# Vision-transformer layer: the softmax shifts of a pair of heads turned by one transpose and spread by VectorE

**Profiler page.** How to read it: one execution, slowest core, us unless ns; L and a number is a source line. 1 busy time by engine, 2 the same in 40 slices (tenths; PEclk the granted TensorE clock), 3 DMA queues, 4 the chain that set the end, 5 groups by cost and what they waited for, 6 DMA issues and landing times.

```text
span 289.3 us, 4804 instructions; the slowest of 8 cores (280.9 to 289.3 us)
## 1 busy us (share of the span) xinstructions
PE 259.9 (90%) x1754; PEld 201.7 (70%) x1754; DVE 180.8 (62%) x447; ACT 115.8 (40%) x217; POOL 87.9 (30%) x132
## 2 busy tenths in 40 slices
PE   6597799986999995999999999999996987979794
PEld 6596667974677584488647676785753686979793
DVE  0958926168498583236527588675830299997872
ACT  1644214131254463123316455444655543415530
POOL 1663500020025812011615142132224071444441
PEclk9799689959599999575559999999998699999868
DMA  7980207999410569703043422022000000000031
GB/s 173 291 286 1 73 2 256 212 198 281 145 47 10 170 222 189 241 2 88 3 91 87 97 56 57 3 54 57 0 0 0 2 0 3 0 0 2 2 109 36
DMA packets 14252, 25.64 MB, mean 89 GB/s; under 512 B 2067, under 2 KB 5526, under 8 KB 14230
## 3 DMA queue, kind: packets, MB, share of 16 engines
q1 hardware_dynamic: 13942, 24.57, 31.9%
q10 hardware_dynamic: 288, 0.78, 1.0%
HBM read 14.85 MB, written 7.34 MB: 77 GB/s over the span
## 4 chain that ended last, share of the span: by engine, by line
PE 63%; DVE 16%; issue 6%; DMA 5%; ACT 4%; POOL 4%; SPq 1%; POOLq 0%; DVEq 0%; ACTq 0%
PE bank L1484 12%; PE bank L1552 10%; PE bank L1519 9%; PE bank L1570 8%; PE bank L1556 8%; PE bank L1533 6%; PE bank L1523 3%; PE bank L1790 3%; DMA oT<-in_L_tok_weighted_sum 2%; DVE qk L1089 2%; DVE qk L1357 2%; DMA x_in<-in_x 2%; DVE xn_next L1099 2%; PE bank L1504 2%; POOL prod L884 1%
## 5 line engine op out<-in xcount | busy, mean ns | idle before, releaser
L1281 DVE TENSOR_REDUCE row_max<-bank 128x1 f32<-128x384 f32 (+3 forms) x128 | 57.7, 484 | 33.2 <-PE bank L1523 32.1
L912 ACT ACTIVATE probs_room<-bank 128x512 f32<-128x512 f32 (+1 forms) x96 | 48.5, 525 | 48.9 <-PE bank L1556 48.4
L765 POOL TENSOR_SCALAR_AFFINE_SELECT probs_room<-probs_room 128x256 f32<-128x256 f32 x64 | 25.1, 416 | 93.8 <-ACT probs_room L912 93.8
L1552 PE MATMUL bank<-q_stack,k_stack 80*128 80x512 f32 (+3 forms) x128 | 51.4, 413 | 1.2 <-ACT probs_room L912 1.2
L1519 PE MATMUL bank<-k_stack,q_stack 80*128 80x384 f32 (+3 forms) x128 | 40.9, 367 | 4.6 <-issue 3.1
L1519 PEld LDWEIGHTS bank<-k_stack,q_stack 80*128 80x128 f32 x128 | 24.5, 210 | 11.3 <-issue 8.3
L1552 PEld LDWEIGHTS bank<-q_stack,k_stack 80*128 80x128 f32 x128 | 27.7, 216 | 3.6 <-issue 1.6
L1570 PE MATMUL bank<-probs_room,v 128*32 128x512 f32 (+3 forms) x256 | 24.9, 542 | 1.5 <-POOL probs_room L765 1.5
L1523 PE MATMUL bank<-causal_b,ident_b 128*128 128x128 bf16 (+1 forms) x96 | 25.7, 268 | 0.0
L1556 PE MATMUL bank<-q_cross,k_cross 66*128 66x512 f32 (+1 forms) x64 | 23.6, 369 | 0.0
L1745 PE MATMUL bank<-down_T,qk 128*128 128x256 f32 x128 | 18.9, 293 | 4.6 <-DVE qk L1089 4.6
(11 more groups left out here) (199 smaller groups left out, 500.9 us busy)
## 6 DMA issues: line engine op xcount, KB each, us to landing
qk_scratch<-qk SPq DMA_DIRECT2D x8, 512.0 KB, 5.0
x_in<-in_x SPq DMA_DIRECT2D x12, 256.0 KB, 7.2
q_stack<-qk_scratch SPq DMA_DIRECT2D x16, 192.0 KB, 3.6
k_stack<-qk_scratch SPq DMA_DIRECT2D x16, 192.0 KB, 4.1
qk_scratch<-qk SPq DMA_DIRECT2D x8, 256.0 KB, 5.4
probs_room<-in_x SPq DMA_DIRECT2D x4, 256.0 KB, 8.8
q_stack<-rope SPq DMA_DIRECT2D x8, 128.0 KB, 2.7
k_stack<-rope SPq DMA_DIRECT2D x8, 128.0 KB, 2.5
```

The lines of the kernel that those rows point to most:

```text
L765: ins = nc.gpsimd.affine_select(pair, pair, [[0, 2], [1, P]], ALU.is_ge, 0.0, base=0, channel_multiplier=-1)
L912: nc.scalar.activation(probs_T[:, at % P_RING, 512 * u:512 * u + n], of("sT", *head, u)[:, 0:n], ACT.Exp, scale=SCALE).then_inc(drained[ba ...
L1281: last = nc.vector.reduce_max(row_max[:, hd % 2, i:i + 1], of("s", k, hd, u)[:, c:c + P * (i + 1)], AX_X)
L1552: nc.tensor.matmul(dst[:, c:c + n], k_stack[0:ROWS, slot, keys], q_stack[0:ROWS, slot, j * P:T], start=j == tiles[0], stop=False, skip_gro ...
```

**Starting point.**

| what | before |
|---|---|
| median of 3 runs (lowest to highest) | 293.65 us (290.75 to 295.64) |
| profiled execution, its time | 291.43 us |
| its span, slowest core (fastest core) | 289.3 us (280.9 us) |
| mean granted TensorE clock of that core | 0.878 |
| TensorE busy | 259.9 us (90%) |
| VectorE busy | 180.8 us (62%) |
| ScalarE busy | 115.8 us (40%) |
| GpSimd busy | 87.9 us (30%) |

**Task.**

```python
h = jnp.einsum('bhid,oi,od->bho', x, weighted_sum, weight)
h = jnp.concatenate([cls_tok, h], axis=1)
h = h + attn(_layernorm(h))
h = h + ffn(h)
# attn: causal softmax attention, 16 heads
scores = jnp.einsum('bqhd,bkhd->bhqk', q, k)
scores = scores + jnp.einsum('bqr,bkr->bqk', q_rope, k_rope)[:, None]
scores = jnp.where(causal[None, None], -jnp.inf, scores / scale)
w = jax.nn.softmax(scores, axis=-1)
attn = jnp.einsum('bhqk,bkhd->bqhd', w, v) @ W_o
```

**Modification.**

`shift` now is a block of the constants' tile, ordered by pair, tile, head, so that a pair's eight columns (4 tiles by 2 heads) are adjacent. One transpose of 128 columns that contain them puts them on partitions 64 to 71 of a bank (the four matmuls before put two rows, 64 and 65, over 512 columns). VectorE multiplies these 8 rows of 128, repeated four times, by a pattern of ones (row (i, j) is one in tile i's columns only) and writes 8 rows of `q_cross` over 512 columns, where ScalarE copied 2 rows before. `k_cross` has ones in the four rows of its head. The transposed-score matmuls contract over 72 rows in place of 66. The transpose reads columns of later heads too, and so waits for one more head's shift than before.

```diff
-    CROSS = 2 * DR + 2
+    CROSS = 2 * DR + 2 * TT
...
-        shift = sb("shift", [P, TT, H], F32R)
+        shift = table("shifts").rearrange("p (m i j) -> p i m j", i=TT, j=2)
+        pick = sb("pick", [P, TT + 2])
...
 (ScalarE, attend)
-                        if pair_at(step):
-
-                            m = (step - 3) // 2
-                            if m >= 2:
-                                act.wait_ge(*full("sT", *head_at(2 * m - 3), 2))
-                            unit = ("m", *pair_at(step))
-                            act.wait_ge(*full(*unit))
-                            copy(q_cross[parts[unit[1]]["attend"]][2 * DR:CROSS, m % 2, :],
-                                 of(*unit)[2 * DR:CROSS, :]
-                                 ).then_inc(drained[bank_of[unit]], 1)
...
 (VectorE)
+                tile_of, head_in_pair = pick[2 * DR:CROSS, 0:TT], pick[2 * DR:CROSS, TT:TT + 2]
+                def pick_rows():
+                    square = ident[2 * DR:CROSS, 2 * DR:CROSS]
+                    nc.vector.tensor_reduce(tile_of, square.rearrange("p (i j) -> p i j", j=2), AX_X, ALU.add)
+                    link(nc.vector.tensor_reduce(head_in_pair, square.rearrange("p (i j) -> p j i", j=2),
+                                                 AX_X, ALU.add))
...
                         nc.vector.tensor_copy(
                             k_cross[image][2 * DR:CROSS, j, :],
-                            table("select")[2 * DR:CROSS, j:j + 1].broadcast_to([2, T])).then_inc(s_select, 1)
+                            head_in_pair[:, j:j + 1].broadcast_to([2 * TT, T])).then_inc(s_select, 1)
+                def shift_rows(step):
+                    k, m = pair_at(step)
+                    turned = ("m", k, m)
+                    if step >= 7:
+                        dve.wait_ge(*full("sT", *head_at(step - 6), 2))
+                    dve.wait_ge(*full(*turned))
+                    nc.vector.tensor_tensor(
+                        q_cross[parts[k]["attend"]][2 * DR:CROSS, m % 2, :].rearrange("p (i n) -> p i n", n=P),
+                        of(*turned)[2 * DR:CROSS, 0:P].unsqueeze(1).broadcast_to([2 * TT, TT, P]),
+                        tile_of.unsqueeze(2).broadcast_to([2 * TT, TT, P]),
+                        ALU.mult).then_inc(drained[bank_of[turned]], 1)
...
 (VectorE, attend, after the row maxima of each sub-step)
+                            if u == 1 and pair_at(step):
+                                shift_rows(step)
                             slot()
...
 (TensorE)
                 def shift_rows(k, m):
-                    pe.wait_ge(s_shift, H * na[k] + 2 * m + 2)
+                    pe.wait_ge(s_shift, min(H * na[k] + 2 * m + 3, H * len(attended)))
                     dst = claim("m", k, m)
-                    for i in range(TT):
-                        last = nc.tensor.matmul(dst[2 * DR:CROSS, i * P:i * P + P],
-                                                shift[:, i, 2 * m:2 * m + 2].bitcast(F32), ident,
-                                                start=True, stop=True)
-                    last.then_inc(filled[bank_of[("m", k, m)]], 1)
+                    first = at["shifts"][0] + 2 * TT * m - 2 * DR
+                    nc.tensor.transpose(dst[:, 0:P], const[:, first:first + P], ident
+                                        ).then_inc(filled[bank_of[("m", k, m)]], 1)
```

More of the change, by code:

```diff
@@ L19, in constant_layout @@
 def constant_layout(head_count, tokens):
-    widths = {"identity": P, "ones": P, "head_of": 2 * head_count, "causal": P, "fold": 64, "select": 2,
+    widths = {"identity": P, "shifts": head_count * tokens // P, "ones": P, "head_of": 2 * head_count, "causal": P, "fold": 64, "select": 2,
               "powers": 8, "rope": tokens}
@@ L1165, in cls @@
                     yield
+                    pick_rows()
                     select_rows(0)
@@ L1265, in p0_exponent @@
                     dve.wait_ge(s_shift, H * (na[k] + 1))
-                    nc.vector.tensor_tensor(denom[:, :, :], shift[:, :, :].bitcast(F32),
-                                            neg_s0[:, image, :, :], ALU.subtract).then_inc(s_p0_in, 1)
+                    nc.vector.tensor_tensor(
+                        denom[:, :, :].rearrange("p i (m j) -> p i m j", j=2), shift,
+                        neg_s0[:, image, :, :].rearrange("p i (m j) -> p i m j", j=2),
+                        ALU.subtract).then_inc(s_p0_in, 1)
                 def attend(k, image, slot):
@@ L1289, in attend @@
                                     nc.vector.scalar_tensor_tensor(
-                                        out=shift[:, :, hd], in0=row_max[:, hd % 2, :], scalar=-1.0,
+                                        out=shift[:, :, hd // 2, hd % 2].bitcast(F32R), in0=row_max[:, hd % 2, :], scalar=-1.0,
                                         in1=neg_s0[:, image, :, hd], op0=ALU.mult,
```

**Estimate beforehand.** The prediction took TensorE to set the pace in attention. It summed -12.5 us on TensorE and a 4.5 us charge for VectorE's products and the longer shift wait to -8 us: 285.5 us, range 279 to 292.

**Effect.** New time over old: 1.1105, so slower.

| | before | after |
|---|---|---|
| median | 292.62 us (5 runs, 288.63 to 295.64) | 323.57 us (5 runs, 322.3 to 324.36) |
| span of the slowest core, profiled | 289.3 us | 321.6 us |
| its mean granted TensorE clock | 0.878 | 0.781 |
| TensorE busy | 259.9 us | 275.0 us |
| VectorE busy | 180.8 us | 193.3 us |

The kernel is slower: ratio 1.1105, 95% interval 1.1025 to 1.1185. Ratios are taken only from runs in which neither die ran behind the other, so a ratio need not be the quotient of two medians; in the profiled execution of after one die did run a little behind (medians 318.5 and 313.1 us), by which its time differs from the runs without that by under 2 us.

What follows compares the result with a forecast made beforehand.

Steps and rivals of the forecast that it cites:

- TensorE would save 12.5 us: Attention on TensorE: one transpose replaces four shift matmuls per pair; 11.7 us at full clock, about 1 more at half clock.
- reckoned at 0.30 us as two records: TensorE, each pair: one transpose takes about 0.30 us, as four records of another took 0.60 us.
- The size of VectorE's product: VectorE in attention: 16 added products of 512 columns out of a bank, 0.69 us each, so 11 us.
- ScalarE loses 16 copies, of little worth: ScalarE in attention: 16 copies of 0.59 us go away, worth little since ScalarE waits for TensorE.
- the longer shift wait: TensorE ahead of the transpose: waits for one more head's shift; little or no wait expected, but no slack.
- I charge both with 4.5 us: VectorE's added products and the transpose's wait for one more head's shift: 4.5 us, 40% of the 11 us added.
- row maxima delayed by the product: VectorE where an image's front or back rides along: nearly full, so the product delays maxima that free the score banks.
- The gain of 8 us: Whole kernel: net -8 us, from -12.5 us on TensorE and a 4.5 us charge.
- The strongest case against the change: Each product wholly in TensorE's path, each longer shift wait 0.3 us more: +16 us against -12.5, ending at 297 us.

**Why the prediction was wrong.**

The kernel took 323.57 us, against 292.62 before; 285.5 was forecast, 279 to 292 as the range. The main cause: the operation that takes the pair's rows out of the bank moved from ScalarE into VectorE's queue, TensorE stands still for it for up to 2.3 us at a time (11.1 us in all on the slowest core), and with such waits its granted clock falls to 0.50 (for about 17 us after the longest one). With the old matmuls and only the copy moved to VectorE the kernel took 313.31 us. With the transpose but the rows spread by ScalarE it took 291.85 us. With VectorE's product put ahead of one row maximum in the changed kernel it took 309.58 us. With useless matmuls put into the five longest of the changed kernel's waits for the product it took 305.16 us, and with the same matmuls elsewhere 325.36 us.

Point by point:

- The forecast that TensorE would save 12.5 us held: the instructions that turn the shifts into rows fell from 19.1 to 5.4 us busy, by 13.7. The transpose had been reckoned at 0.30 us as two records, since four records in a row took 0.60 us. Those four records were four transposes: a transpose is one record, of 0.27 us at full clock here and 0.34 us in the mean, and back to back they overlap. Four transposes were taken for two, and an overlapped time for that of one alone: two errors that offset each other, so this price came out right by luck.
- The size of VectorE's product held too: 0.69 us was reckoned, 689 ns measured, 11.0 us in all.
- "ScalarE loses 16 copies, of little worth" is where the reading began to go wrong. ScalarE's busy time was indeed worth nothing. Its readiness was: it sat waiting for the shift matmuls (17.7 us of idle time before 15 of the 16 copies) and took the rows at once. That slack was what kept TensorE from waiting: with the old matmuls and only the copy moved to VectorE it waited 8.2 us on one core. The question for VectorE was not whether it has room on average (62% busy), but what stands ahead of the product in its order: for one pair of heads, around 177 us on the slowest core, the product began 2.9 us after the transpose had ended.
- The step that failed is the price put on the product's place and the longer shift wait together: "I charge both with 4.5 us", 40% of the 11 us added to VectorE. The waits for the product alone were 11.1 us. Half clock took 35.6 us more, a term that the sum did not have at all (estimated as the cores' mean span less that span times the mean granted clock: 28.4 us before, 64.0 after). Most of it hangs on these waits: 24.2 us go when ScalarE spreads the rows, and 22.3 us with useless matmuls in the five longest waits (8.3 us with the same matmuls elsewhere). The prediction looked only for row maxima delayed by the product. It missed that the next head's scores take the very bank that the product has to free.
- The longer shift wait, feared as the other part of that term, is small: 0.4 us ahead of the transpose on the slowest core, up to 1.4 us on others, and 296.98 us with it alone in the kernel before (ratio 1.013, interval 0.999 to 1.027).
- The gain of 8 us would not have come without the queue either. With ScalarE spreading the rows the saved work was there (10.0 us less of span times clock), but half clock took 11.4 us more than in the kernel before, and the time was 291.85 us, not measurably less. What lowers the clock there is open.
- The strongest case against the change was put at 297 us. It counted each product as lying wholly on TensorE's path, and even so fell 27 us short, again for want of the clock.

The trace before had the clue (core 6; a timeline row, then windows of 2 us with TensorE's busy time first and the granted clock after the five engines):

```profile
115.27 0.48 PE L1519 MATMUL bank<-k_stack,q_stack 80*128 80x384 f32 x2 [3.07 <-issue]
...
114.00:116.00 2.00, 0.73 (x5) 0.67 (x6) 0.02 (x1) 0.00 (x0) 0.00 (x0) 1.00 1.09 162
116.00:118.00 2.00, 2.00 (x12) 1.28 (x14) 1.94 (x4) 0.63 (x2) 0.00 (x0) 0.59 0.96 287
118.00:120.00 2.00, 2.00 (x12) 0.45 (x13) 0.07 (x1) 0.56 (x1) 0.00 (x0) 0.50 1.05 401
...
124.00:126.00 2.00, 2.00 (x19) 1.87 (x17) 1.73 (x5) 1.67 (x5) 0.77 (x2) 1.00 0.00 0
126.00:128.00 2.00, 2.00 (x14) 2.00 (x14) 0.00 (x0) 0.00 (x0) 0.00 (x0) 0.65 0.03 8
128.00:130.00 2.00, 2.00 (x10) 1.05 (x9) 0.45 (x2) 0.00 (x0) 0.00 (x0) 0.50 0.00 0
```

TensorE idles for 3.07 us, and the granted clock goes from 1.00 to 0.59 and then 0.50. The same trace shows that a wait is not the only thing by which the clock falls: its longest stretch at 0.50, from 126.6 to 150.5 us, begins after TensorE has been busy throughout since 116 us. No run isolates what starts it. The Trainium skill, "TensorE: Matmul & The Clock Gate", section "HAM oscillation — how this bites in real kernels", tells of a kernel whose waits for data put TensorE back to half clock again and again, and advises to restructure the loop so that it stays busy. The traces here agree in kind; its waits were on DMA, and here waits on VectorE of 2.0 to 2.3 us were followed by half clock. At the longest of them the clock stayed at 1.00 once matmuls were put into it.

A second rule was a rival. "Part 4: PE-mode transpose" of the same page of the Trainium skill says that transposes do not count as activity of TensorE in the way matmuls do. As the main cause of this loss it falls: with all 16 transposes in place and ScalarE spreading the rows, the kernel took 291.85 us. Whether it has a part in that kernel's clock of 0.861, against 0.901 before, no run here tells.

**What to carry to other kernels.**

Where one engine sets the pace, ask of each operation that it waits for what stands ahead of it in the queue of the engine that does it, and not how busy that engine is on average. An idle engine that drains a bank at once is a resource, and moving its work to a busier one can cost many times the work itself. When TensorE is at full clock, price each new wait of about 2 us as the wait plus a stretch at half clock (here 3 to 17 us long), and if the wait can't be removed, try work of no use in its place (here 323.57 became 305.16 us).

**What the runs showed of the hardware that was not expected.**

- Waits of 2.27 us and 2.00 us on TensorE, each after a stretch at 1.00, were followed by a granted clock of 0.50 for 3 to 17 us, although TensorE was busy again. With useless matmuls put into the longest of them, 0.85 us of idle time was left, and the clock stayed at 1.00.
- Half clock also began without any wait: in the kernel before at 126.6 us, for 23.9 us, and in the changed kernel at 139.9 us, for 20.5 us, each time with TensorE shown as busy without a break (core 6).
- In the changed kernel the clock came back at 197.9 us, in a dense run of value matmuls, and not in the mixed score blocks ahead of it, in which TensorE was shown as fully busy too. At 95.5 us it came back in such score blocks, so no rule follows from this.
- VectorE takes as long for 2 partitions of 512 columns out of a bank as for 8: 689 ns for the plain copy and for the product of two broadcast operands. ScalarE's four copies of 8x128 took 343 ns each, 1.37 us for a pair, against 0.59 us for its one copy of 2x512 before.
